# Fewer, larger transfers over interleaved rows, with the shift rows sent from ScalarE's queue

### What is the reference?

```python
q, k, v = (split_heads(x @ w.T + b, 16) for w, b in ((q_w, q_b), (k_w, k_b), (v_w, v_b)))   # x is layer-normed
scores = einsum('bhqd,bhkd->bhqk', q / sqrt(16), k)
attn = softmax(scores, axis=-1)
ctx = einsum('bhqk,bhkd->bhqd', attn, v)
out = ctx.transpose(0, 2, 1, 3).reshape(b, s, d) @ out_w.T + out_b
x1 = query + layernorm(out)
# then: x1 + layernorm(routed experts + shared expert)
```

### What was edited?

- `load_stack` interleaves the rows of the three parts: part t of a pair of heads goes to every fourth partition from t, in one transfer of 256 KB for each part and pair of heads, 6 for a stack where 12 of 128 KB were. The rows of zeros come ahead of them, in one transfer where there were two. The stack has a semaphore for each pair of heads, and TensorE waits for the second pair four chunks later.
- The shift row is row 3 of each 64 (row 32 before). It is sent in two transfers where four were, issued by ScalarE right behind its copy, which it waits for; `load_shift` is gone from SyncE's order.
- `gather` takes every second partition of `o_sb` in one transfer for the context and one for the sums, where there were four of each; the values lie in `v_quad` in every second column accordingly, written so by GpSimd's copy.
- The stack of the next batch's second quad is issued ahead of `store_x1`.

```diff
@@ -16,6 +16,9 @@
 UNITS = STEPS * CHUNKS
 RING = 3
 VW = 2 * DH
+
+
+SHIFT_ROW, ZERO_ROW = 3, 7
 
 HEAD_AT = (1, 3, 0, 2)
 
...
@@ -250,12 +253,12 @@
 
             return B * PER_BATCH[kind] + (i + 1)
 
-        GATHER_INC = 16 * 2 * 4
+        GATHER_INC = 16 * 2
 
         def split_no(B, f, k):
             return 4 * B + 2 * k + f
 
-        STACK_INC = 16 * (4 * 3 + 2)
+        STACK_INC = (16 * 4, 16 * 3)
 
 
 
@@ -342,26 +345,15 @@
                 if not first:
 
                     sp.wait_ge(st_ready, 4 * (UNITS * (B - 1) + 16 * (q + 1)))
-                for j in range(4):
-                    h, p, base = 4 * q + j, j // 2, 64 * (j % 2)
-                    src = slice(DH * (h % 8), DH * (h % 8) + DH)
-
-                    for rows, pair in ((0, slice(0, 4, 2)), (16, slice(1, 3)), (48, slice(0, 4, 3))):
-                        sp.dma_start(qk_stack[q][base + rows:base + rows + DH, p, :, :].bitcast(F32),
-                                     projected(B, m)[src, pair, :].bitcast(F32)).then_inc(stack_loaded[q], 16)
-                for base in (0, 64):
-
-                    sp.dma_start(qk_stack[q][base + 32:base + 33, :, 0, :].bitcast(F32),
-                                 qk_stack[q][base + 33:base + 34, :, 0, :].bitcast(F32)).then_inc(stack_loaded[q], 16)
-
-            def load_shift(B, s):
-
-                q, f = (s // 2) % QUADS, s % 2
-                sp.wait_ge(job_read["SH"], nth("SH", B, s))
-                for j in range(4):
-                    row = 64 * (j % 2) + 32
-                    sp.dma_start(q_stack[q][j // 2][row:row + 1, f * HALF:(f + 1) * HALF].bitcast(F32),
-                                 shift_row[f][HC * j:HC * (j + 1), :].bitcast(F32)).then_inc(shift_loaded, 16)
+
+                sp.dma_start(qk_stack[q][SHIFT_ROW:SHIFT_ROW + 65:64, :, 0, :].bitcast(F32),
+                             qk_stack[q][ZERO_ROW:ZERO_ROW + 65:64, :, 0, :].bitcast(F32)).then_inc(stack_loaded[q][0], 16)
+                for p in range(2):
+                    at = DH * ((4 * q + 2 * p) % 8)
+                    for t, pair in enumerate((slice(0, 4, 2), slice(1, 3), slice(0, 4, 3))):
+                        sp.dma_start(qk_stack[q][t:128:4, p, :, :].bitcast(F32),
+                                     projected(B, m)[at:at + 2 * DH, pair, :].bitcast(F32)
+                                     ).then_inc(stack_loaded[q][p], 16)
 
             def gather(B, s):
 
@@ -369,10 +361,9 @@
                 if q % 2 == 0 and B + q > 0:
                     sp.wait_ge(ctx_split, split_no(B, f, 0) + 1 if q else split_no(B - 1, f, 1) + 1)
                 sp.wait_ge(o_stored, STEPS * B + s + 1)
-                for j in range(4):
-                    to = 64 * (q % 2) + DH * j
-                    sp.dma_start(o_part[f][to:to + DH, :], o_sb[32 * j:32 * j + DH, :]).then_inc(gathered, 16)
-                    sp.dma_start(sum_part[f][to:to + DH, :], o_sb[32 * j + DH:32 * j + 2 * DH, :]).then_inc(gathered, 16)
+                to = slice(64 * (q % 2), 64 * (q % 2) + 64)
+                sp.dma_start(o_part[f][to, :], o_sb[0:128:2, :]).then_inc(gathered, 16)
+                sp.dma_start(sum_part[f][to, :], o_sb[1:128:2, :]).then_inc(gathered, 16)
 
             def load_residual(B, f):
                 wait_apart(sp, x1_stored, 16 * (2 * B + f + 1), passed["sp"])
...
@@ -462,20 +450,16 @@
                 if not (last or next_last):
                     load_x(b + 2)
                 gather(b, 3)
-                load_shift(b, 5)
                 if last:
                     for e in range(6, EARLY):
                         load_w(e)
                 gather(b, 4)
-                load_shift(b, 6)
                 if not last:
                     load_stack(b + 1, 0, False)
+                    load_stack(b + 1, 1, False)
                 if not first:
                     store_x1(b - 1, 1)
-                if not last:
-                    load_stack(b + 1, 1, False)
                 gather(b, 5)
-                load_shift(b, 7)
                 if last:
                     for e in range(EARLY, ALL_E):
                         load_w(e)
...
@@ -540,7 +522,7 @@
                 s = S % STEPS
                 q, f, p, e = s // 2, s % 2, j // 2, j % 2
                 if kc == 0 and i == 0:
-                    pe.wait_ge(shift_loaded, 64 * (S + 1))
+                    pe.wait_ge(shift_loaded, 32 * (S + 1))
                 if tile >= LATE + 6:
                     pe.wait_ge(exp_done, tile - 6 + 1)
                 elif tile >= LATE + RING:
@@ -763,9 +745,10 @@
                 job(kind, 0, i, job_bank=first_bank[n % 2], banks=2)
             pe.wait_ge(job_read["QK"], nth("QK", 0, 7))
             before.clear()
-            pe.wait_ge(stack_loaded[0], STACK_INC)
             for S in range(2):
                 for n in range(4 * CHUNKS):
+                    if n == 0 or n == 4 * HC:
+                        pe.wait_ge(stack_loaded[0][n // (4 * HC)], STACK_INC[n // (4 * HC)])
                     smax(S, S, n // 4, n % 4, False)
                 if S == 0:
                     job("SH", 0, 0)
@@ -780,10 +763,11 @@
                     s, kc = u // CHUNKS, u % CHUNKS
                     U, S = UNITS * b + u, STEPS * b + s
                     maxima = s + 2 < STEPS or not last
-                    if kc == 0 and s % 2 == 0:
-                        if maxima:
-                            B2 = b if s < 6 else b + 1
-                            pe.wait_ge(stack_loaded[(s // 2 + 1) % QUADS], STACK_INC * (B2 + 1))
+                    if s % 2 == 0 and kc % HC == 0 and maxima:
+
+                        B2, p = b if s < 6 else b + 1, kc // HC
+                        pe.wait_ge(stack_loaded[(s // 2 + 1) % QUADS][p], STACK_INC[p] * (B2 + 1))
+                    if s % 2 == 0 and kc == 0:
                         pe.wait_ge(v_copied, QUADS * b + s // 2 + 1)
 
                     with_job = among_scores(u, first, last)
...
@@ -885,9 +870,14 @@
                 elif kind == "SH":
                     f, S = i % 2, STEPS * B + i
                     if S > 1:
-                        act.wait_ge(shift_loaded, 64 * (S - 1))
+                        act.wait_ge(shift_loaded, 32 * (S - 1))
                     nc.scalar.activation(shift_row[f][:, :], job_bank[0:4 * HC, 0:CH], ACT.Copy,
                                          scale=-1.0).then_inc(job_read["SH"], 1)
+                    act.wait_ge(job_read["SH"], nth("SH", B, i))
+                    q = (i // 2) % QUADS
+                    for p in range(2):
+                        act.dma_start(q_stack[q][p][SHIFT_ROW:SHIFT_ROW + 65:64, f * HALF:(f + 1) * HALF].bitcast(F32),
+                                      shift_row[f][2 * HC * p:2 * HC * (p + 1), :].bitcast(F32)).then_inc(shift_loaded, 16)
                 elif kind == "OP":
                     f, h = i // 2, i % 2
                     if h == 0 and B > 0:
...
@@ -1523,8 +1515,8 @@
                 wait_apart(pool, job_read["V"], nth("V", B, 3), passed["pool"])
                 if not first:
                     wait_apart(pool, pv_done, UNITS * (B - 1) + 16 * (q + 1), passed["pool"])
-                g.tensor_copy(v_quad[q][:, :, :].rearrange("p c (h w) -> p c h w", h=4)[:, :, :, 0:DH],
-                              v_stage[:, :, 4 * q:4 * q + 4, :]).then_inc(v_copied, 1)
+                g.tensor_copy(v_quad[q][:, :, :].rearrange("p c (n t) -> p c n t", t=2)[:, :, :, 0],
+                              v_stage[:, :, 4 * q:4 * q + 4, :].rearrange("p c h d -> p c (h d)")).then_inc(v_copied, 1)
 
             def residual(B, f):
                 H = 2 * B + f
```

More of the change, by code:

```diff
@@ L218, in both_stages @@
         x1_stored = sem("x1_stored")
-        stack_loaded = [sem(f"stack_loaded{q}") for q in range(QUADS)]
+        stack_loaded = [[sem(f"stack_loaded{q}_{p}") for p in range(2)] for q in range(QUADS)]
         v_copied = sem("v_copied")
@@ L388, in _ @@
                     load_x(1)
-                    load_shift(0, 0)
                 sp.wait_ge(stacks_set, 5 * (q + 1))
@@ L445, in batch @@
                     load_residual(b - 1, 0)
-                load_shift(b, 1)
                 if last:
@@ L454, in batch @@
                     gather(b, s)
-                    load_shift(b, s + 2)
                     if last and s == 1:
@@ L485, in batch @@
                 gather(b, 6)
-                if not last:
-                    load_shift(b, 8)
             for b in range(BATCHES):
@@ L875, in job @@
                         for q in ((2, 3) if m == 0 else (0, 1)):
-                            act.wait_ge(stack_loaded[q], STACK_INC * (B + m))
+                            for p in range(2):
+                                act.wait_ge(stack_loaded[q][p], STACK_INC[p] * (B + m))
                     nc.scalar.activation(half_of(B, i, 0), job_bank[:, :],
@@ L926, in weight_hi @@
                     for q in (2, 3):
-                        act.wait_ge(stack_loaded[q], STACK_INC * BATCHES)
```

(7 more changed lines are left out.)

### What did one profiled run look like?

One profiled execution on the slowest core, in us unless ns is written; L12 is line 12 of the kernel. 1 busy time (PEld: TensorE's weight loads), 2 busy tenths in 40 slices (PEclk: granted clock), 3 DMA queues, 4 the chain that ended last, 5 costly groups with the idle time before them and its releaser, 6 DMA issues.

```text
span 2879.6 us, 49724 instructions
## 1 busy us (share of the span) xinstructions
PE 2694.3 (94%) x17634; PEld 1769.8 (61%) x17634; DVE 2208.8 (77%) x4585; ACT 1628.8 (57%) x3159; POOL 1039.2 (36%) x1057
## 2 busy tenths in 40 slices
PE   4999999999989999999998899999999999999997
PEld 2434444444444444444443378888888888888886
DVE  4798898899989988988988767666666666666664
ACT  1477777777777777777777853333333333333332
POOL 4042572553544534735635655111111111111112
PEclk8799999999999999999999999999999999999999
DMA  5203414333233134133243233232222222232221
GB/s 93 49 27 56 64 42 71 57 72 64 61 62 64 42 64 64 41 65 63 47 76 85 76 89 89 82 81 82 78 80 74 76 82 81 79 81 78 82 71 55
DMA packets 136649, 197.46 MB, mean 69 GB/s; under 512 B 22337, under 2 KB 84817, under 8 KB 134353
## 3 DMA queue, kind: packets, MB, share of 16 engines
q1 hardware_dynamic: 136400, 194.29, 30.7%
HBM read 108.74 MB, written 17.30 MB: 44 GB/s over the span
## 4 chain that ended last, share of the span: by engine, by line
PE 58%; DVE 16%; SPq 16%; POOL 4%; issue 3%; DMA 1%; ACT 1%; POOLq 0%; ACTq 0%; DVEq 0%
PE y_bank L748 13%; PE g_bank L734 13%; DVE score_max L1119 13%; PE u_bank L734 13%; SPq L350 9%; PE o_bank L574 7%; PE sm_bank L564 6%; PE st_bank L551 3%; SPq L363 2%; SPq L374 2%; SPq L375 2%; SPq L354 1%; DVE qk_parts L1141 1%; POOL recip_tmp L1506 1%; POOL recip L1511 1%
## 5 line engine op out<-in xcount | busy, mean ns | idle before, releaser
L1119 DVE TENSOR_REDUCE score_max<-sm_bank 128x1 f32<-128x512 f32 x2048 | 1280.2, 682 | 173.5 <-PE sm_bank L564 169.9
L1011 ACT ACTIVATE probs<-st_bank 128x512 f32<-128x512 f32 x2023 | 1078.7, 603 | 338.1 <-PE st_bank L551 330.1
L564 PE MATMUL sm_bank<-qk_stack 64*128 64x512 f32 x2048 | 828.7, 467 | 86.3 <-DVE score_max L1119 71.4
L551 PE MATMUL st_bank<-qk_stack 64*128 64x512 f32 x2023 | 757.4, 433 | 30.1 <-DMA qk_stack<-shift_row 28.3
L564 PEld LDWEIGHTS sm_bank<-qk_stack 64*128 64x128 f32 x2048 | 371.3, 191 | 461.6 <-DVE score_max L1119 420.9
L574 PE MATMUL o_bank<-probs,v_quad 128*32 128x512 f32 x4096 | 559.5, 619 | 17.8 <-DMA qk_stack<-qk_stack 16.4
L551 PEld LDWEIGHTS st_bank<-qk_stack 64*128 64x128 f32 x2023 | 358.6, 189 | 262.1 <-ACT probs L1011 188.6
L1266 DVE TENSOR_TENSOR h<-gate_act,u_bank 128x512 f32<-128x512 f32 x256 | 176.2, 688 | 311.0 <-ACT gate_act L966 310.9
L966 ACT ACTIVATE gate_act<-g_bank 128x512 f32<-128x512 f32 x272 | 162.8, 598 | 415.6 <-PE u_bank L734 415.5
L977 ACT ACTIVATE h_hi<-h 128x512 fp32r<-128x512 f32 x272 | 172.1, 633 | 327.5 <-DVE h L1269 289.8
L1549 POOL TENSOR_SCALAR f_x_in<-f_x_in,f_mv,f_rstd 128x256 f32<-128x256 f32 x64 | 90.5, 1423 | 620.4 <-DVE f_rstd L1180 620.4
(11 more groups left out here) (216 smaller groups left out, 4377.9 us busy)
## 6 DMA issues: line engine op xcount, KB each, us to landing
cb<-comb_dram SPq DMA_DIRECT2D x256, 256.0 KB, 3.7
qk_stack<-qk_parts SPq DMA_DIRECT2D x360, 128.0 KB
x_in<-in_x SPq DMA_DIRECT2D x8, 1024.0 KB, 5.7
o_part<-o_sb SPq DMA_DIRECT2D x256, 32.0 KB, 1.9
sum_part<-o_sb SPq DMA_DIRECT2D x256, 32.0 KB, 1.9
x_res<-in_x SPq DMA_DIRECT2D x16, 512.0 KB, 3.9
x<-x_res SPq DMA_DIRECT2D x16, 512.0 KB, 3.3
f_x_in<-x SPq DMA_DIRECT2D x16, 512.0 KB, 4.0
```

The source lines that it names most:

```text
L551: mm(bank_of(tile)[:, :], k_stack[q][p][rows, kc * CH:(kc + 1) * CH], q_stack[q][p][rows, f * HALF:(f + 1) * HALF], start=True, stop=True) ...
L564: mm(sm_bank[n % RING][:, :], q_stack[q][p][rows, tok:tok + CH], k_stack[q][p][rows, half * HALF:(half + 1) * HALF], start=True, stop=True ...
L1011: nc.scalar.activation(probs[kc % 2][:, HEAD_AT[j], :], bank_of(4 * U + j)[:, :], ACT.Exp).then_inc(exp_done, 1)
L1119: v.reduce_max(score_max[f][:, HC * (2 * p + e) + c, half:half + 1], sm_bank[n % RING][:, :], AX_X).then_inc(smax_read, 1)
```

### How long did it take before?

| what | before |
|---|---|
| median of 3 runs | 2877.35 us (2876.29 to 2879.11) |
| the profiled execution: its own time, its span | 2881.35 us, 2879.6 us |
| mean granted TensorE clock | 0.973 |
| TensorE matmul busy | 2694.3 us (94%) |
| VectorE busy | 2208.8 us (77%) |
| ScalarE busy | 1628.8 us (57%) |
| GpSimd busy | 1039.2 us (36%) |
| attention, from 460 to 652 us: TensorE, VectorE, ScalarE busy | 176.57, 173.16, 147.32 us of 192 |

### What was expected?

TensorE, busy nearly throughout, was taken to bound the kernel: 27 us off for shift rows, about 15 for stacks, about 6 at the start, 12 added for ScalarE; net 36 off, 2841 us, 8 in 10 between 2818 and 2866 us.

### What happened to the run time?

Run time went down by 1.8%.

The kernel after takes 2825.41 us (median of 4 runs, 2824.88 to 2826.45) against 2876.82 us before; the ratio is 0.9821, 95% interval 0.9804 to 0.9838, so 51 us or 1.8% less. The prediction said 2841 us.

The account below looks back on a forecast made before the run.

Parts of the forecast that it names:

- What bounds it: TensorE, whole kernel: its idle time behind transfers, 28.3 us for shift rows, 16.4 and 11.2 us for stacks, is the most removable.
- Larger transfers will hardly make them faster.: Stack copies: same bytes, transfer engines already 0.87 busy at 119 GB/s, so larger transfers bring hardly any speed.
- Shift rows late because of SyncE's order, back by ScalarE's queue: Shift rows wait behind gathers and stacks in SyncE's order; issued by ScalarE, 27 of 28.3 us come back.
- ScalarE's price: Two issues and a wait in each of 64 steps, 1.4 us a step, mostly absorbed by three score banks; 12 us charged.
- The half waits and the gathers: TensorE waits for half a stack, gathers cost SyncE two issues, not eight: about 15 of 16.4 us of stack waits cleared.

### Why was the prediction right, and where its steps missed?

The kernel became 51 us faster (2825.4 against 2876.8 us, ratio 0.9821), where 36 us were forecast. The main cause of the gain is the copy of the query and key stacks inside the chip: two stacks held SyncE's order for 25.9 us before and for 16.4 us after, and so the shift rows and stacks that TensorE waited for are no longer late. With the large stack transfers as the only change, everything else as before, the kernel took 2805 us (ratio 0.9739).

**What bounds it.** It was said that TensorE's idle time behind transfers, 55.9 us, is the most to be won. Of these 53.3 us went, where 48 were forecast. As a bound it missed: the stacks alone gave 75 us. After a stall the granted clock stands at the lower level for some us (0.55 and 0.60 over 8 us after a stall of about 3 us), so each stall also slows the matmuls behind it. With the shift rows left on SyncE, TensorE's busy time fell from 2694.3 to 2663.1 us for the same matmuls, and the mean clock rose from 0.973 to 0.988. This term, up to 31 us, was missing from the sum; together with the 53.3 us of waits it makes 84.5 us, and the span shrank by 83.0 us. The page "TensorE: Matmul & The Clock Gate" of the Trainium skill, in its part on the HAM clock gate, has the clock set by how busy the array was recently; the trace agrees as far as the lower clock comes after the idle stretch.

**"Larger transfers will hardly make them faster."** This failed. It read a transfer share of 0.87 at 119 GB/s as a limit of bytes; after, the share was 0.95 at 200 GB/s. The share is no sign of the full rate: with the large stack transfers as the only change it was 0.85 and the rate 158 GB/s. With the rows interleaved but the transfers still sent head by head, each three from the same 16 partitions, nothing changed (2874 us, 26.1 us for two stacks). The same twelve transfers with the two heads in turn gave 2805 us and 19.9 us. The Trainium skill, page "SBUF — State Buffer", section "Door 1: The DMA port swizzle", says that the rate goes by how many of 16 ports a range of partitions reaches: 16 partitions reach 4 ports, about 109 GB/s, and 32 reach 8, about 218 GB/s. By it three transfers in a row from the same 16 partitions would be held near 109 GB/s and transfers from 32 near 218; measured were 119 GB/s, somewhat above the page's figure, and 200 GB/s, somewhat below. That partitions read together are what limits is inferred: the run that changed only the rows written stayed slow, but no run changed only the rows read, and with the heads in turn the halves written take turns as well.

**Shift rows late because of SyncE's order, back by ScalarE's queue.** The lateness was read rightly and another queue ends it: with the shift rows alone moved to ScalarE the kernel took 2839 us (ratio 0.9858). But it was not needed. With the stacks fast and the shift rows still on SyncE no wait for them was left, and the kernel took 2800 us (ratio 0.9722). The two remedies cure the same stall, and the second pays for nothing.

**ScalarE's price.** 0.2 us a step, 12 us in all, were charged. The full change is 28 us slower than the same kernel with the shift rows on SyncE (ratios 0.9821 and 0.9722), 0.4 us a step. Of it 14 us are TensorE's waits for exponentials (2.8 to 16.9 us); TensorE's busy time is 17 us longer, 2663.1 to 2680.1 us, at nearly the same clock (0.988 and 0.987), 9.9 us of it in the shifted scores, and why stays open. The mechanism was right: three score banks absorb part of ScalarE's pause. The length of the pause was right too: 88 us in all were forecast, and the issues took 75.5 us, with 0.03 us a step for the wait. What was mis-sized is the part that reaches the end: 12 us were charged and 28 us measured. With four issues in place of two the issues took 189 us and the kernel lost 177 us against the one with the shift rows on SyncE (2977 us, ratio 1.0339): nearly all of the pause then goes through, 117 us of it as waits for exponentials, with a lower clock behind it (0.961).

**The half waits and the gathers.** About 15 us were put down to them together. Without the half waits the kernel took 2832 us (ratio 0.9828, not told apart from the full change), only the first wait growing from 2.6 to 6.7 us (11.2 us before the change). With the gathers as before it took 2801 us where it took 2800 with them changed. The waits for stacks went with the faster copy.

So the direction was right, and that 36 us came near 51 us is in part luck, as two errors partly cancelled: the gain without ScalarE's issues was 80 us (ratio 0.9722) where 48 were forecast, and their price 28 us where 12 were.

### What carries over to other kernels?

Before a transfer is moved to another queue, look at what it queues behind: if that is a copy inside the chip at a high share and a low rate, order or shape the copy so that transfers in flight touch different partitions, and measure it; here the order alone made the difference. An issue on an engine that computes in the inner loop must fit into the slack of the banks behind it; find that slack by doubling the issues once. Count a stall of TensorE at more than its length, since the granted clock falls after it.

### What did the runs show of the hardware that was not expected?

- The same twelve transfers of 128 KB took SyncE 10.8 to 11.4 us a stack to issue when three in a row read the same 16 partitions, and 8.0 to 9.1 us when the two sets of 16 took turns; six of 256 KB from 32 partitions took 6.6 to 7.4 us.
- Transfer shares of 0.87, 0.85 and 0.95 went with 119, 158 and 200 GB/s.
- One transfer issue on ScalarE took 0.52 us at the median and up to 2.1 us; 8 of 128 took over 1 us, all while stacks were being copied. In the kernel with four a step, four in a row took 5.00 us in such a place. The Trainium skill, page "DMA: Bandwidth & Descriptors", section "Issuing engines are not separate DMA queues", says that issuing from several engines only saves the sequencer's time, as all run on the same engines. The runs fit this: behind the slow copy the shift rows gained by leaving SyncE's order (2839 us), and with the fast copy they gained nothing. The time was spent on the engine whose exponentials TensorE waits for: 28 us for 128 issues, 177 us for 256.
- After a stall of TensorE of about 3 us the granted clock was 0.55 and 0.60 over the next 8 us, and 1.00 again behind them.
